# One core, four fused layers: the gate and hidden products of the last layer as seven block products per pair of halves

## The chip, the core and the metric

The kernel runs on one core of a Trainium2 chip. The metric is the device time of one execution in microseconds (us), lower is better. The engines are TensorE (PE, its weight loads PEld), VectorE (DVE), ScalarE (ACT), GpSimd (POOL) and SyncE (SP); here SP only issues DMAs. Each engine takes its instructions strictly in the order written, and waits on semaphores where the program says so.

## What is computed

The input x is 32 sequences of 128 tokens with 512 features (one sequence is one tile of 128 x 512), and cond, 128 numbers per sequence. Four layers follow:

```
x = layernorm(x) * w + b, plus tanh(cond @ lin_w.T + lin_b), again * w + b
x = x + act_quant((h @ up_val.T) * gelu(h @ up_gate.T)) @ ternary(down_w).T     h = x * (cond scale) * rms(x)
x = x + adapter of the sequence: relu(x @ Wd + bd) @ Wu + bu                  Wd, Wu made from cond
x = x + a_alpha * attention(gamma * rms(x) + beta)                           16 heads of 32
u = gamma * rms(x) + beta                                                    512 features
x = x + f_alpha * ((silu(u @ gate_w.T) * (u @ hidden_w.T)) @ out_w.T + out_b)  gate_w, hidden_w: 2048 x 512
```

All products but that with the ternary weights are made to fp32 accuracy: each operand is split into a rounded "hi" part and the rest "lo", and a product is three matmuls (hi hi, hi lo, lo hi) into the same PSUM bank.

## The kernel before

There are three stages, each a program per engine, written out by hand; the order on an engine is the order of the lines.

**Stage A** (`phase_a`, L196) does the first two layers, one tile after the other. `features` (L636) makes per-sequence numbers on PE; `rows_first`, `conditions`, `rows_last` (L464 to L481) on DVE finish them, ACT stores three rows per sequence to DRAM (L452) and loads one back as `shift` (L456). SP starts with all loads in one go (L322 to L335): small ones, x, the up weights (four blocks of 2 MB), the first two of four blocks of the down weights. Each up block is split by ACT (`weights_hi`, L385) and DVE (`weights_lo`, L513). In the rounds of tiles 0 and 1, DVE also sums the magnitudes of the down weights (`magnitude`, L486) and makes them ternary (`ternary`, L501); the first product with them (`down`, L684) waits for the last.

**Stage B** (`phase_b`, L728) does the adapter and the attention, in rounds; a round has work of four neighbouring tiles, so that the last rounds, 31 to 33, only finish. It takes `fill` functions by which stage C puts its first work between B's lines. Rounds 31, 32 and 33 are given out by C (`first_rounds`, L1255): in 31 come the squares of C's first four tiles, in 32 their transposes, and so on, until the first `u` is there.

**Stage C** (`phase_c`, L1213) is the last layer. Its 32 tiles go in eight groups of 512 tokens. All gate and hidden weights are split once, in the first group, and stay in SBUF (`w_hi`, `w_lo`, L1221). For a group, the loop over 16 blocks j of 128 features of the 2048 does: gate block, 4 chunks x 3 matmuls into one bank; hidden block, 12 matmuls into another (L1586 to L1593); then `down` (L1566) of the block before, 4 tiles x 3 matmuls, summed over j in four banks. A matmul here has 128 x 128 stationary numbers and 512 columns. ACT takes the silu of the gate bank (L1425), DVE multiplies it with the hidden bank (L1502), ACT and DVE split the result (L1433, L1504). The out weights of a block, `d_raw`, are loaded anew for each group and block (L1304), and split by ACT (L1428) and POOL (L1384); two buffers of each. The next group's tiles are prepared between the blocks: square (L1443), power (POOL, L1375, L1377), scaling (L1448), transposes (L1601), scale and bias (L1455, four per tile), split (L1461, L1536).

## Time and profile before

| what | us |
|---|---|
| three timed runs: median, lowest, highest | 2794.6, 2794.39, 2796.1 |
| the profiled execution: its own time | 2794.95 |
| its span, first to last instruction | 2793.1 |
| stage A: first product of tile 0, first product with the ternary weights, end about | 50.25, 111.60, 986 |
| stage C: first product, last product's result read | 1711.64, 2784.00 |
| mean granted TensorE clock | 0.983 of full speed |

A timeline row reads: start, duration, engine, line and operation, output and inputs, and in brackets how long the engine had been idle and what ended that. A row of the list of groups reads: line, engine, operation, output and inputs, count | busy us in all, mean ns of one | idle before. In a row of stretches come the length, busy us and count of each engine, the granted clock (1.00 is 2.4 GHz, 0.50 is 1.2 GHz), the share of the DMA engines and GB/s. A matmul's duration includes its drain; how fast matmuls follow each other is read from their starts.

### The profile page before, as it was taken

The page shows a single profiled execution, that of the slowest core. Times are in us where ns is not written, and L with a number is a line of the kernel's source. Part 1 is how long each engine was busy: PE and PEld are TensorE (multiplying, and loading weights), DVE is VectorE, ACT ScalarE, POOL GpSimd, SP SyncE. Part 2 cuts the span into 40 slices and gives each one's busy share as a digit, 9 for nine tenths or more (in the row PEclk, how much of TensorE's full clock was granted, in tenths as well). Part 3 has the DMA queues.
Part 4 walks back from the last instruction along what each step waited for, and adds up shares of the span by engine and source line. Part 5 has one row for each costly group of instructions (what it writes and reads, how often), then busy time and mean ns, then how long its engine had stood idle before and what let it go on. Part 6 is the DMA issues. An engine that isn't in the chain of part 4 may idle for free.

```text
span 2793.1 us, 36667 instructions
## 1 busy us (share of the span) xinstructions
PE 2680.1 (96%) x13265; PEld 2062.3 (74%) x13296; DVE 1227.4 (44%) x2035; ACT 1028.6 (37%) x1915; POOL 709.3 (25%) x698
## 2 busy tenths in 40 slices
PE   4899999999999979999999998999999999999998
PEld 3666677676677757777777776888888888888887
DVE  4743444434444457766777774322222222222222
ACT  3122222222222156666666664433232323333221
POOL 1111121211112244444444432212121121121112
PEclk7999999999999989999999998999999999999999
DMA  6456666566663221121111113212212121121221
GB/s 250 111 141 164 166 163 164 140 170 162 162 158 72 92 90 57 57 75 56 56 56 66 65 65 117 76 50 68 67 55 72 61 69 65 57 76 45 88 71 46
DMA packets 293235, 268.33 MB, mean 96 GB/s; under 512 B 210352, under 2 KB 210352, under 8 KB 291184
## 3 DMA queue, kind: packets, MB, share of 16 engines
q1 hardware_dynamic: 292704, 265.82, 33.1%
q8 instruction: 87, 1.43, 0.2%
q10 hardware_dynamic: 400, 0.72, 0.1%
q14 instruction: 44, 0.36, 0.0%
HBM read 207.57 MB, written 42.14 MB: 89 GB/s over the span
## 4 chain that ended last, share of the span: by engine, by line
PE 76%; issue 10%; POOL 5%; DVE 3%; DMA 3%; ACT 2%; SPq 0%; POOLq 0%; DVEq 0%; ACTq 0%
PE bank L135 22%; PE bank L137 22%; PE bank L136 22%; PE bank L691 4%; PE bank L679 2%; POOL b_prob L868 2%; PE bank L1104 2%; POOL b_x_bu L878 1%; DMA c_d_raw<-in_out_t 1%; PE bank L1179 1%; POOL b_x L893 1%; PE bank L1601 1%; DMA a_hq_t<-a_h_q 0%; PE bank L669 0%; PE bank L1142 0%
## 5 line engine op out<-in xcount | busy, mean ns | idle before, releaser
L135 PE MATMUL bank<-a_up_hi,a_h_hi 128*128 128x512 f32 x1024 | 416.7, 407 | 8.2 <-DVE a_h_lo L541 3.7
L135 PE MATMUL bank<-c_u_hi,c_w_hi 128*128 128x512 f32 x1024 | 403.7, 394 | 0.0
L137 PE MATMUL bank<-a_up_hi,a_h_lo 128*128 128x512 f32 x1024 | 402.1, 393 | 0.0
L137 PE MATMUL bank<-c_u_hi,c_w_lo 128*128 128x512 f32 x1024 | 401.2, 392 | 0.0
L136 PE MATMUL bank<-c_u_lo,c_w_hi 128*128 128x512 f32 x1024 | 401.1, 392 | 0.0
L136 PE MATMUL bank<-a_up_lo,a_h_hi 128*128 128x512 f32 x1024 | 400.9, 392 | 0.0
L1502 DVE TENSOR_TENSOR c_prod<-bank,c_prod 128x512 f32<-128x512 f32 x128 | 88.5, 692 | 642.3 <-PE bank L137 642.3
L1384 POOL TENSOR_TENSOR c_d_lo<-c_d_raw,c_d_hi 128x512 fp32r<-128x512 f32 x128 | 164.6, 1286 | 780.0 <-ACT c_d_hi L1428 780.0
L523 DVE TENSOR_TENSOR a_hidden<-bank,a_hidden 128x512 f32<-128x512 f32 x128 | 88.4, 691 | 472.5 <-PE bank L137 472.5
L135 PEld LDWEIGHTS bank<-a_up_hi,a_h_hi 128*128 128x128 f32 x1024 | 193.6, 189 | 102.9 <-issue 53.7
L395 ACT ACTIVATE a_hidden<-bank 128x512 f32<-128x512 f32 x128 | 76.5, 597 | 439.2 <-PE bank L137 427.9
L1425 ACT ACTIVATE c_prod<-bank 128x512 f32<-128x512 f32 x128 | 76.5, 598 | 432.2 <-PE bank L137 431.2
L137 PEld LDWEIGHTS bank<-a_up_hi,a_h_lo 128*128 128x128 f32 x1024 | 193.5, 189 | 42.4
L137 PEld LDWEIGHTS bank<-c_u_hi,c_w_lo 128*128 128x128 f32 x1024 | 192.0, 187 | 43.5
L136 PEld LDWEIGHTS bank<-c_u_lo,c_w_hi 128*128 128x128 f32 x1024 | 192.1, 188 | 42.2
L135 PEld LDWEIGHTS bank<-c_u_hi,c_w_hi 128*128 128x128 f32 x1024 | 192.1, 188 | 42.2
L136 PEld LDWEIGHTS bank<-a_up_lo,a_h_hi 128*128 128x128 f32 x1024 | 193.9, 189 | 37.9
L136 PE MATMUL bank<-c_d_lo,c_s_hi 128*128 128x512 f32 x512 | 199.8, 390 | 0.0
L135 PE MATMUL bank<-c_d_hi,c_s_hi 128*128 128x512 f32 x512 | 199.6, 390 | 0.0
L137 PE MATMUL bank<-c_d_hi,c_s_lo 128*128 128x512 f32 x512 | 199.4, 389 | 0.0
L868 POOL TENSOR_TENSOR b_prob<-b_prob,b_inv 128x512 f32<-128x512 f32 x128 | 133.1, 1041 | 147.6 <-DVE b_inv L1042 147.5
L1433 ACT ACTIVATE c_s_hi<-c_prod 128x512 fp32r<-128x512 f32 x128 | 80.6, 630 | 239.6 <-DVE c_prod L1502 239.6
(188 smaller groups left out, 4574.2 us busy)
## 6 DMA issues: line engine op xcount, KB each, us to landing
a_ring<-in_gen_t SPq DMA_DIRECT2D x128, 512.0 KB, 4.6
c_d_raw<-in_out_t SPq DMA_DIRECT2D x128, 256.0 KB, 2.9
gen_dram<-a_stage SPq DMA_DIRECT2D x128, 128.0 KB, 5.0
a_x<-in_x SPq DMA_DIRECT2D x32, 256.0 KB, 4.3
a_raw_up_raw<-in_up_t SPq DMA_DIRECT2D x4, 2048.0 KB, 19.3
x_dram<-a_x SPq DMA_DIRECT2D x32, 256.0 KB, 3.0
b_first_adapter<-gen_dram SPq DMA_DIRECT2D x16, 512.0 KB, 3.8
b_adapter<-gen_dram SPq DMA_DIRECT2D x16, 512.0 KB, 3.8
```

What stands on the lines that cost most here:

```text
L135: nc.tensor.matmul(out, a[0], b[0], start=first, stop=False)
L136: nc.tensor.matmul(out, a[0], b[1], start=False, stop=False)
L137: return nc.tensor.matmul(out, a[1], b[0], start=False, stop=last)
L395: nc.scalar.activation(hidden[:, j * 512:(j + 1) * 512], gate_bank[j % 2][:, :], ACT.Gelu)\
L523: nc.vector.tensor_tensor(part, val_bank[j % 2][:, :], part, ALU.mult).then_inc(s["hid"], 1)
L679: done = nc.tensor.matmul(gen_bank[j * NT:(j + 1) * NT, :].rearrange("b (k i) -> b k i", k=2 * GK), cond[:, :], ring[:, :, j * GI:(j + 1) ...
L691: done = nc.tensor.matmul(y_bank[:, :], hq_t[:, f, :], g.down_q[:, f, :], start=(f == 0), stop=(f == Q - 1))
L868: nc.gpsimd.tensor_tensor(prob[c % 2][:, :, :], prob[c % 2][:, :, :], inv[c % 2][:, :].unsqueeze(2).to_broadcast([P, HC, P]), ALU.mult)\
L1384: nc.gpsimd.tensor_tensor(d_lo[j % 2][:, :], d_raw[j % 2][:, :], d_hi[j % 2][:, :].bitcast(F32), ALU.subtract).then_inc(s["d_lo"], 1)
L1425: nc.scalar.activation(prod[:, :], b_gate[:, :], ACT.Silu).then_inc(s["silu"], 1)
L1433: nc.scalar.activation(s_hi[j % 2][:, :], prod[:, :], ACT.Copy).then_inc(s["s_hi"], 1)
L1502: nc.vector.tensor_tensor(prod[:, :], b_hid[:, :], prod[:, :], ALU.mult).then_inc(s["prod"], 1)
```

## The change

**Stage C.** The tiles go in four sets of eight (1024 tokens), each of two halves of 512 tokens. Write a feature block's weights as a 2 x 2 matrix (rows: gate, hidden; columns: the first and second 256 input features) and a set's u as another (rows: those 256 features; columns: the two halves). The 2 x 2 product is made by seven block products (A11 B11, A12 B21, S2 T2, S1 T1, S3 T3, A22 T4, S4 B22; S and T are sums and differences of blocks) in place of eight. One block product is 2 chunks x 3 matmuls of 512 columns, `term` in the diff. A unit u is one feature block of one set: seven terms into three banks. Between terms ACT copies a bank out three times (`copy`), and DVE adds the copies to other banks (`add_gate1`, `add_hidden2`, `add_gate2`). The result of the first half of tokens goes to `down` in the next unit, that of the second half is kept in SBUF (`s2`) and all 16 of its downs follow in one run at the set's end.

The weight sums S are made by POOL in set 0 (`combine_w`, four 128 x 256 operations), split by ACT (128 x 1792) and DVE, and stored to DRAM (`keep_w`); sets 1 to 3 load the splits back, 1.83 MB a unit (`load_w`, four DMAs), and for the first two units of a set during the run of downs. POOL also takes the second product of a unit (`second`) and, in two stretches of a set, out_b * alpha + residual (`residual`, four 128 x 256 operations for a tile). The buffers of d, and of s, are three in the run of downs and two before it. Of the next set's u, the differences T and the splits (`difference`, `upper`, `lower`, 128 x 1024) are made at the end of the units and in the run of downs.

**The end of stage B.** Five rounds, 29 to 33, are now given out. The squares of C's first eight tiles lie in rounds 29 and 30, their transposes, scaling and scale-and-bias in round 31 (`extra`), differences and splits in round 32, the lo part of the first weights after round 33.

**Stage A.** SP loads up block 0 and x of tile 1, then waits for the first `shift` before blocks 1 to 3. DVE does `token_stats` and `rows_first` first and `conditions` later; ACT does block 1's hi part before the first square; the magnitudes go from DVE to ACT; mean and ternary weights come after the second multiply of tile 1's round; the matmul that sums over partitions comes after `up(t, 1)`.

The diff, cut to its core:

```diff
-LAST_ROUNDS = NT - 1
+LAST_ROUNDS = NT - 3
...
-        for j in range(2):
-            sp.dma_start(up_raw[:, j, :, :, :], a["up_t"][j, :, :, :, :]).then_inc(g.landed[j], 16)
-        load_x(Tile(0, 1))
-        for j in range(2, J):
+        for j in range(J):
+            if j == 1:
+                load_x(Tile(0, 1))
+                sp.wait_ge(s_shift[0], 16)
             sp.dma_start(up_raw[:, j, :, :, :], a["up_t"][j, :, :, :, :]).then_inc(g.landed[j], 16)
...
+        def magnitude(k):
...
+            act.wait_ge(g.parts[k], 16)
+            nc.scalar.activation(g.down_q[:, part, :].rearrange("p q d -> p (q d)"),
+                                 down_raw[k % 2][:, :, :].rearrange("p q d -> p (q d)"), ACT.Abs,
+                                 accum_out=w_sum[:, k:k + 1]).then_inc(s_wsum, 1)
...
+            multiply(t, 1)
             if t.i == 1:
+                mean()
+                dve.wait_ge(s_wq, 4)
+                dequantize(p)
+                ternary(0)
                 ternary(1)
-            multiply(t, 1)
...
+        last.sync(rounds[1], lambda: [load_x(n) for n in range(6, 10)])
+        for n in range(10, 14):
+            load_x(n)
+        sp.wait_ge(last.s["v_ps"], NT)
+        load_raw(0)
+        for n in range(14, 16):
+            load_x(n)
...
         for e in range(SETS):
             for j in range(Q):
+                if e and 1 <= j < Q - 1:
+                    load_w(u + 1)
+                if j or e:
+                    load_down(k + 1)
...
+                if e == 0 and j + 1 < Q:
+                    if j + 2 < Q:
+                        load_raw(j + 2)
...
+                    keep_w(j + 1)
...
     def _(pool):
...
             for j in range(Q):
+                u, k = Q * e + j, 2 * Q * e + j
+                if j:
+                    second(u - 1)
+                down_lo(k)
+                if e == 0 and j + 1 < Q:
+                    combine_w(j + 1)
+                if e + 1 < SETS and 1 <= j <= 8:
+                    rstd(8 * (e + 1) + j - 1)
+                if 5 <= j < 9:
+                    residual(2 * e, j - 5)
+            for j in range(Q):
+                if j == 0:
+                    down_lo(2 * Q * e + Q)
+                    second(Q * e + Q - 1)
+                if j + 1 < Q:
+                    down_lo(2 * Q * e + Q + j + 1)
+                if 9 <= j < 13:
+                    residual(2 * e + 1, j - 9)
...
     def _(act):
...
+                if j:
+                    hidden_hi(k - 1)
...
+                copy(u, 0, p1s)
+                if more and 1 <= j <= 8:
+                    square(8 * (e + 1) + j - 1, junk[:, :])
+                if j:
+                    silu(u - 1, g2, "c12", "silu2")
+                copy(u, 1, u2s)
+                silu(u, g1, "c11", "silu1")
+                if more and 2 <= j <= 9:
+                    adapt(8 * (e + 1) + j - 2)
+                copy(u, 2, u3s)
+                if e == 0 and j + 1 < Q:
+                    weights_hi(j + 1)
...
     def _(dve):
...
+                if j:
+                    hidden_lo(k - 1)
+                if e and j == 0:
+                    for q in range(4):
+                        scale(2 * e - 1, q)
+                    for q in range(4):
+                        finish(2 * e - 1, q)
+                add_gate1(u)
+                add_hidden2(u)
+                if e == 0 and j + 1 < Q:
+                    weights_lo(j + 1)
...
+                multiply(u)
+                add_gate2(u)
+            hidden_lo(2 * Q * e + Q - 1)
+            hidden_lo(2 * Q * e + Q)
+            for j in range(Q):
+                k = 2 * Q * e + Q + j
+                if j == 0:
+                    for q in range(4):
+                        scale(2 * e, q)
+                if j + 1 < Q:
+                    hidden_lo(k + 1)
+                if j in (1, 2):
+                    for q in (2 * j - 2, 2 * j - 1):
+                        finish(2 * e, q)
+                if more and 1 <= j < 10:
+                    combos(e + 1, j + 1)
...
     def _(pe):
...
+        def term(u, m, n, to, first):
...
+            for c in range(2):
+                part = slice(c * P, (c + 1) * P)
+                pairs = ((w_hi, u_hi), (w_hi, u_lo), (w_lo, u_hi))
+                for i, (w, x) in enumerate(pairs):
+                    done = nc.tensor.matmul(to[:, :], w[u % 2][:, m, part], x[n][:, c, :], start=first and c + i == 0,
+                                            stop=c == 1 and i == 2, skip_group_check=not first)
...
+                if u:
+                    pe.wait_ge(s["prod"], u)
+                term(u, A11, B11, b_x, True).then_inc(s["xz"], 1)
...
+                term(u, A12, B21, b_z, True).then_inc(s["xz"], 1)
+                if e + 1 < SETS and 2 <= j <= 9:
+                    transpose(8 * (e + 1) + j - 2)
+                pe.wait_ge(s["cp"], 3 * u + 1)
+                term(u, S2, T2, b_x, False).then_inc(s["xz"], 1)
...
+                term(u, S1, T1, b_y, True).then_inc(s["y"], 1)
+                pe.wait_ge(s["cp"], 3 * u + 2)
+                term(u, S3, T3, b_x, False).then_inc(s["xz"], 1)
+                if j:
+                    down(k - 1)
+                pe.wait_ge(s["cp"], 3 * u + 3)
+                term(u, A22, T4, b_x, False).then_inc(s["xz"], 1)
+                pe.wait_ge(s["c22"], u + 1)
+                term(u, S4, B22, b_y, False).then_inc(s["y"], 1)
+            for j in range(Q - 1, 2 * Q):
+                down(2 * Q * e + j)
```


## Rows read from the trace of the kernel before

**Rows 1.** The page: busy time by engine; chain that ended last.

```profile
PE 2680.1 (96%) x13265; PEld 2062.3 (74%) x13296; DVE 1227.4 (44%) x2035; ACT 1028.6 (37%) x1915; POOL 709.3 (25%) x698
...
PE 76%; issue 10%; POOL 5%; DVE 3%; DMA 3%; ACT 2%; SPq 0%; POOLq 0%; DVEq 0%; ACTq 0%
```

**Rows 2.** Stretches: start of A, end of B, stage C.

```profile
0.00:50.20 50.20, 13.24 (x50) 8.32 (x50) 14.68 (x17) 15.16 (x14) 7.00 (x18) 0.65 0.76 295
50.20:117.80 67.60, 57.55 (x218) 43.64 (x220) 57.62 (x70) 15.21 (x25) 11.72 (x14) 0.86 0.34 101
...
1658.80:1680.30 21.50, 20.02 (x132) 15.65 (x129) 15.55 (x29) 13.43 (x26) 8.62 (x13) 1.00 0.35 123
1680.30:1711.60 31.30, 20.56 (x110) 14.07 (x109) 15.84 (x27) 15.32 (x33) 8.16 (x7) 0.73 0.09 26
1711.60:2784.00 1072.40, 1070.96 (x4721) 874.26 (x4720) 280.00 (x384) 331.16 (x623) 219.37 (x193) 1.00 0.22 69
```

**Rows 3.** Timeline, ACT in stage C: starts of two neighbouring blocks, twice.

```profile
2594.69 0.60 ACT L1425 ACTIVATE c_prod<-bank 128x512 f32<-128x512 f32 x1 [3.55 <-PE bank L137]
...
2603.03 0.60 ACT L1425 ACTIVATE c_prod<-bank 128x512 f32<-128x512 f32 x1 [2.12 <-PE bank L137]
...
2759.52 0.60 ACT L1425 ACTIVATE c_prod<-bank 128x512 f32<-128x512 f32 x1 [4.08 <-PE bank L137]
...
2767.68 0.60 ACT L1425 ACTIVATE c_prod<-bank 128x512 f32<-128x512 f32 x1 [4.08 <-PE bank L137]
```

**Rows 4.** Groups of instructions on POOL, DVE and ACT.

```profile
L1384 POOL TENSOR_TENSOR c_d_lo<-c_d_raw,c_d_hi 128x512 fp32r<-128x512 f32 x128 | 164.6, 1286 | 780.0 <-ACT c_d_hi L1428 780.0
...
L859 POOL TENSOR_TENSOR b_adapter<-b_adapter,b_late_base 128x1024 f32<-128x1024 f32 x16 | 38.6, 2414 | 44.0 <-DMA b_adapter<-gen_dram 44.0
...
L1504 DVE TENSOR_TENSOR c_s_lo<-c_prod,c_s_hi 128x512 fp32r<-128x512 f32 x128 | 100.8, 787 | 106.9 <-ACT c_s_hi L1433 106.9
...
L1502 DVE TENSOR_TENSOR c_prod<-bank,c_prod 128x512 f32<-128x512 f32 x128 | 88.5, 692 | 642.3 <-PE bank L137 642.3
...
L1494 DVE TENSOR_TENSOR c_w_lo<-c_raw_w_raw,c_w_hi 128x1024 fp32r<-128x1024 f32 x16 | 19.5, 1218 | 0.0
...
L1433 ACT ACTIVATE c_s_hi<-c_prod 128x512 fp32r<-128x512 f32 x128 | 80.6, 630 | 239.6 <-DVE c_prod L1502 239.6
...
L1415 ACT ACTIVATE c_w_hi<-c_raw_w_raw 128x1024 fp32r<-128x1024 f32 x16 | 16.7, 1049 | 0.8 <-DMA c_raw_w_raw<-in_ffn_w 0.8
...
L1455 ACT ACTIVATE c_ada<-bank,keep_cond_f 128x128 f32<-128x128 f32 x112 | 41.7, 451 | 0.0
```

**Rows 5.** Timeline, DVE and POOL in stage C near 1893 us.

```profile
1893.28 1.36 DVE L1504 TENSOR_TENSOR c_s_lo<-c_prod,c_s_hi 128x512 fp32r<-128x512 f32 x1 [1.49 <-ACT c_s_hi L1433]
...
1892.80 1.29 POOL L1384 TENSOR_TENSOR c_d_lo<-c_d_raw,c_d_hi 128x512 fp32r<-128x512 f32 x1 [6.04 <-ACT c_d_hi L1428]
```

**Rows 6.** DMA: a stretch of stage A's first loads; issues of weight loads.

```profile
10.00:15.00 5.00, 3.79 (x22) 2.32 (x20) 0.00 (x0) 0.97 (x2) 0.62 (x1) 0.98 1.02 436
...
c_raw_w_raw<-in_ffn_w SPq DMA_DIRECT2D x16, 512.0 KB, 4.9
```

**Rows 7.** Timeline, DVE and PE where stage C begins.

```profile
1711.85 0.69 DVE L1091 TENSOR_TENSOR b_y_alpha<-bank,b_alpha 128x512 f32<-128x512 f32 x1 [5.20 <-PE bank L137]
...
1711.64 0.39 PE L135 MATMUL bank<-c_u_hi,c_w_hi 128*128 128x512 f32 x1
```

**Rows 8.** Timeline of stage A's start on ACT, POOL, PE; one DVE group.

```profile
23.36 0.40 ACTq L452 DMA_DIRECT2D row_dram<-a_early_row_out  x1
...
39.18 1.26 POOL L374 TENSOR_TENSOR a_x<-a_x,a_shift 128x512 f32<-128x512 f32 x1 [14.04 <-DMA a_shift<-row_dram]
...
50.25 0.80 PE L135 MATMUL bank<-a_up_hi,a_h_hi 128*128 128x512 f32 x1 [3.70 <-DVE a_h_lo L541]
...
111.60 6.17 PE L691 MATMUL bank<-keep_down_q,a_hq_t 128*128 128x512 bf16 x15 [5.51 <-DVE keep_down_q L511]
...
L488 DVE TENSOR_REDUCE a_quant<-a_early_down_raw 128x1 f32<-128x2048 f32 x4 | 9.0, 2270 | 0.0
```

More of the change, by code:

```diff
@@ L990, in body @@
             exp(v, 3)
+            extra(7)
             fill(2)
@@ new lines, in phase_c, with put @@
+    SETS, HALF = NT // 8, 4 * P
+    KH = 2 * P
+    at = last.at
+    def put(name, where, shape, dtype=F32):
+        return Plan(nc, where, "c")(name, shape, dtype)
+    wf = put("wf", at["wt_hi"], [P, 8, KH])
+    behind = at["wt_hi"] + 8192
+    out_b, junk = put("out_b", behind, [P, D]), put("junk", behind + 6144, [P, D])
+    u_hi = [put(f"u_hi{i}", at["wt_hi"] + 16384 + i * 4096, [P, 2, HALF], F32R) for i in range(6)]
+    u_hi.append(put("u_hi6", at["q_s"], [P, 2, HALF], F32R))
+    u_lo = [put(f"u_lo{i}", at["wt_lo"] + 16384 + i * 4096, [P, 2, HALF], F32R) for i in range(7)]
@@ new lines, in phase_c @@
+    d_lo.append(d_lo2)
+    d_raw = [parts("d_raw0", [P, D]), put("d_raw1", behind + 2048, [P, D]), put("d_raw2", behind + 6144, [P, D])]
+    s_split = Plan(nc, at["v_s0"], "c")
+    s_hi = [s_split(f"s_hi{i}", [P, HALF], F32R) for i in range(2)]
+    s_lo = [s_split(f"s_lo{i}", [P, HALF], F32R) for i in range(2)]
+    s_hi.append(s_hi2)
+    s_lo.append(s_lo2)
+    res_at = Plan(nc, at["q_hi0"], "c")
+    res = [res_at(f"res{q}", [P, D]) for q in range(4)]
+    w_hi = [put(f"w_hi{i}", at[f"k_hi{i}"], [P, 7, KH], F32R) for i in range(2)]
@@ new lines, in phase_c @@
+    w_lo = [put(f"w_lo{i}", at[f"k_lo{i}"], [P, 7, KH], F32R) for i in range(2)]
+    bias = [put(f"bias{i}", at[f"k_hi{i}"] + 7168, [P, D // 2]) for i in range(2)]
+    s2_at = [Plan(nc, at["shifted0"], "c"), Plan(nc, at["x3_0"], "c"), Plan(nc, behind + 4096, "c")]
+    s2 = [s2_at[0 if j < 9 else 1 if j < 15 else 2](f"s2_{j}", [P, HALF]) for j in range(Q)]
+    uf = [put(f"uf{i}", (at["y_alpha"] + 2048, at["ada_lo"] + 2048)[i // 2] + i % 2 * 4096, [P, 2, HALF])
+          for i in range(4)]
+    tm = put("tm", g.late_at, [P, 2, HALF])
@@ new lines, in phase_c, with slot, uses, prior @@
+    slots = [k % 2 if k % (2 * Q) < Q else (k - Q) % (2 * Q) % 3 for k in range(2 * Q * SETS)]
+    def slot(k):
+        return slots[k]
+    def uses(k):
+        return slots[:k + 1].count(slots[k])
+    def prior(k):
+        return max([i for i in range(k) if slots[i] == slots[k]], default=-1)
+    source = {B11: uf[0], B21: uf[2], B22: uf[3], T1: tm, T2: tm, T3: uf[1], T4: tm}
+    rounds = [Tile(0, t) for t in range(LAST_ROUNDS, NT + 2)]
+    s_in, in_left, s_raw = g.a_again, 16, sem("c_raw")
@@ new lines, in store @@
+        def store(h, q):
+            sp.wait_ge(s["yx"], 4 * h + q + 1)
+            sp.dma_start(out[h * 4 + q, :, :], al[q][:, :]).then_inc(s_stored[q], 16)
+        for n in range(2):
+            sp.wait_ge(last.stored[n], 16 * 4)
+        sp.wait_ge(last.s["adp"], 1)
+        for n in range(2):
+            load_x(n)
+        last.sync(rounds[0], lambda: [load_x(n) for n in range(2, 6)])
+        last.sync(rounds[1], lambda: [load_x(n) for n in range(6, 10)])
+        for n in range(10, 14):
+            load_x(n)
@@ new lines, in uppers, with first_adapt @@
+        def uppers(i):
+            for n in ((0, 1), (2, 3), (4, 5), (6,))[i]:
+                upper(0, n)
+            if i == 3:
+                act.wait_ge(last.s["score"], (NT - 1) * C)
+                weights_hi(0)
+        def first_adapt(i):
+            adapt(i)
+        last.scalar(rounds[0], squares_at(0))
+        last.scalar(rounds[1], squares_at(4))
+        last.scalar(rounds[2], extra=first_adapt)
+        act.wait_ge(last.s["v_ps"], NT)
+        last.scalar(rounds[3], uppers)
@@ new lines, in finish, with first_combos @@
+        def finish(h, q):
+            dve.wait_ge(s["ya"], 4 * h + q + 1)
+            nc.vector.tensor_tensor(al[q][:, :], al[q][:, :], res[q][:, :], ALU.add).then_inc(s["yx"], 1)
+        def first_combos(i):
+            for n in ((0, 1, 2), (3, 4, 5, 6), (7, 8, 9, 10), ())[i]:
+                combos(0, n)
+        for t in rounds[:2]:
+            last.vector(t)
+        last.vector(rounds[2], extra=normalize)
+        dve.wait_ge(last.s["v_ps"], NT)
+        dve.wait_ge(last.s["adp"], NT)
@@ L1605, in first_transpose @@
-        def first_transpose(q):
-            wait(pe, s["xn"], first, GROUP, q + 1)
-            if q == GROUP - 1:
-                wait(pe, s["ada"], first, GROUP, 1)
-            for c in range(C):
-                here = slice(c * P, (c + 1) * P)
-                done = nc.tensor.transpose(b_first[q][:, here], x_first[q][:, here], g.ident[:, :])
-            done.then_inc(s["xnt"], 1)
-        last.tensor(first_rounds[0])
-        for what in ("q", "v", "k_lo"):
-            pe.wait_ge(last.s[what], NT)
@@ new lines, in down @@
+        def down(k):
+            pe.wait_ge(s["s_lo"], k + 1)
+            pe.wait_ge(s["d_lo"], k + 1)
+            for q in range(4):
+                if k % Q == 0 and k:
+                    pe.wait_ge(s["ya"], 4 * (k // Q - 1) + q + 1)
+                done = product3(nc, b_out[q][:, :], [x[slot(k)][:, q * P:(q + 1) * P] for x in (s_hi, s_lo)],
+                                [x[slot(k)][:, :] for x in (d_hi, d_lo)], k % Q == 0, k % Q == Q - 1)
+            done.then_inc(s["out"], 1)
+        for t in rounds[:2]:
+            last.tensor(t)
```

775 lines of the change are left out of this document (402 added, 373 removed).

## Prediction

> **What bounds the kernel now.** I read the busy times and the chain of waits first, then stretches stage by stage, then single rows. PE is busy 96% of the span, and the chain that ended last runs on PE for three quarters of it [rows 1]. In stage C nothing else can matter: in 1072.4 us PE is busy 1070.96 at full clock, with ACT at 31%, DVE at 26%, POOL at 20% [rows 2]. So a matmul that goes away there saves its pitch, as long as the other engines keep up, and they have never been asked to. PE has room in two other places: the first 50 us (busy 13.24) with the 68 us after them (57.55), and the end of B, where the two stretches have PE idle 1.5 and 10.7 us [rows 2].
>
> The sum is made against the profiled execution, 2794.95 us (span 2793.1); the runs' median, 2794.6, is the same within 0.35. Differences under 0.2% (5.6 us) can't be told from no change.
>
> **What it saves.** A block takes 8.16 or 8.34 us, with 24 up and 12 down matmuls, and odd and even groups differ [rows 3]. If every matmul of the first kind had one pitch, 8.16 / 36 = .2267; the slower blocks put .18 on 24 up matmuls, .2342; mean .2304. Seven products for eight is 42 up matmuls a unit for 48, 384 fewer of 3072: 384 x .2304 = -88.5. Should the new ones all run at .2267 or .2342, the 2688 left move the sum by -10 or +10. Four tiles fewer are transposed inside C, some .5 each: -2. Together **-90.5**.
>
> The Trainium skill ("TensorE: Matmul & The Clock Gate", "Back-to-back issue gap") gives N/2.4 + 2.5 ns, 215.7 ns at 512 columns; by it the saving is 82.8 and the sum 6 us later. The rows here are slower than it, and the rows decide.
>
> **What it adds in set 0.** Sizes that are new come from slopes. POOL takes 1.29 for 512 and 2.41 for 1024 columns, so .72 for 256; DVE .69 (the short ones of L1504) and 1.22, so 2.0 for 1792; ACT .63 and 1.05, so 1.68 for 1792 [rows 4]. A unit is 42 x .2304 + 12 x .2267 = 12.4. In one, POOL does `second` 1.3, `down_lo` 1.3, `combine_w` 2.9; they start behind the second silu and end about 9.2 into the unit, ACT's hi part follows (1.68), then DVE's lo part (2.0), and behind that on DVE waits `multiply` (.69), for which the next unit's first term waits. Only the seventh term, 1.4, covers it. I get .9 a unit in the eight units in which ACT and POOL also prepare tiles, .55 in the six others: 10.5, plus 2 for DVE and POOL in each other's way: **+12.5**, between 0 (POOL early) and 30 (2 us each). The first unit has no unit before it to make its successor's weights: raw load (512 KB takes 4.9 [rows 6]), combine, hi, lo, multiply: **+2.9**. Weights stored and loaded again, 1.83 MB a unit, I cost at nothing: the loads ran at 436 GB/s [rows 6], so 4.2 us against 12.4; without that cover each of 48 units would wait. Copies (three of .6 on ACT) and adds (three of .69 on DVE) lie beside terms of other banks: nothing, and a few tenths a unit if ACT is late.
>
> **Set ends and starts.** The run of downs begins behind multiply, hi, lo and the PE drain, 3.0 against the seventh term's 1.4: 1.65; and 16 downs later in each set `scale` must free the banks, .95. Four sets: **+10.4** (6 to 14). The next set's first unit has scale and finish ahead of its first add on DVE: .9 x 3, **+2.7**.
>
> **The runs of downs.** Each step is 2.72 of PE, and carries `down_lo` (POOL, 1.29) and `hidden_lo` (DVE, .69); nine steps a set also a difference or a lo part (1.22), two steps two `finish` (1.38), four a `residual` (4 x .72 = 2.9). Do POOL and DVE run beside each other? At 1893.28 DVE's L1504 took 1.36, beginning in POOL's 1.29 of 1892.80 and ending .55 after it [rows 5]; alone it is .69, so .14 overlapped. L1502, which reads PSUM, has .692 in 128 calls, never disturbed; L1504's mean is .787 [rows 4]. Today such a meeting costs nothing, as half of each engine's time is free; in the runs nearly every operation meets. Put in series, a step is 1.98, with a combination 3.2 (.48 late), with finish too 4.6 (1.86), with a residual 4.9 (2.16, the one with both 3.4): 16.5 a set for three sets, 9.9 for the last, 59 in all. Three buffers let two steps be ahead (5.4 a set), and .14 x 25 pairs overlap (3.5): 7.6 x 3, and 2.5 in the last set: **+25**. Ends: nothing (no meeting: DVE and POOL alone both fit in 2.72 but for a few steps) and 59. Loads of the residual behind others on SP: **+1**.
>
> The Trainium skill ("SBUF — State Buffer", "SBUF: two separate sides") says that a DVE operation with two SBUF inputs and a GpSimd operation that reads SBUF hold their common port pair exclusively, whole instructions long. The row agrees but for .14 of overlap; by the rule, without it, this term is 12 larger and the time 2783.
>
> **The end of B.** Rounds 29 and 30 get eight squares: +3. In round 31 ACT is busy 13.4 of 21.5 [rows 2]; scale and bias of eight tiles are 32 x .451 = 14.4 [rows 4], while four squares and two weight splits go (about 4.6): 23 us of ACT in 21.5, and each transpose waits for the adapt before it, on an engine whose other work B's own PE steps wait for. Also SP issues the loads of tiles 6 and 7's second copy only after the wait for round 31's `v_ps` and the raw weights: +8. In round 32, DVE gets 11 x 1.22 = 13.4 and loses some 5, ACT 7 x 1.05; rounds 32 and 33 hold 31.3 us with DVE busy 15.8 [rows 2], but all must end before round 33: +9. Together **+20**, between 6 (it fills the 12 us in which PE is idle anyway) and 35. After the last round, DVE still does its L1091 (.69, at 1711.85 after PE had already gone over to C at 1711.64 [rows 7]) and then 2.0 of `weights_lo(0)`, before which no product can start: **+3**. The clock, .73 in the last stretch [rows 2], will be low longer: **+2**.
>
> **The start of A.** The row store goes at 23.36 since ACT waits for all of DVE's rows; tile 0 goes on at 39.18 when `shift` lands [rows 8]. Put ahead, the store can go near 12, and the two landings no longer share the queues with 6 MB of up weights: some 11 earlier for the first product of 50.25. Up blocks 1 to 3 then come behind it, 2 MB at 436 GB/s = 4.8 each [rows 6], about as fast as ACT and DVE split them. Four magnitudes of 2.27 leave DVE, for whose ternary weights PE idled 5.5 at 111.60 [rows 8]. Against that stand later blocks and an ACT that now splits and sums: **-13** (-18 to -5).
>
> **Sum:** -90.5 + 12.5 + 2.9 + 10.4 + 2.7 + 26 + 20 + 3 + 2 - 13 = -24; 2794.95 - 24 = **2771**.
>
> **Rivals.**
> 1. *The work beside PE is hidden.* The combinations find gaps in the runs of downs (cost 4 for 26), and B's end absorbs more (12 for 20): 2741. For it: the low shares of DVE, ACT and POOL in C [rows 2] and PE's idle time at B's end. Against: strict order on DVE, ACT and POOL.
> 2. *The runs of downs are bound by DVE and POOL in turn*, slower. One mechanism: hidden_lo, combinations and down_lo in series, and look-ahead of no use since the late engine uses it up in the first steps and never gets ahead again: 59 for 25, so 2805. It decides from a loss of some 54 in the four runs together, .8 a down matmul group. For it: L1504 doubled [rows 5]. Against: it was one meeting, most L1504 stay near .69. The skill's rule of the port pair, named above, stands behind it.
> 3. *It doesn't do what it says:* the new up matmuls, whose stationary blocks come from buffers that are rewritten each unit, or copies that are late by .2 each, take a sixth of the saving: 48 units x 3 copies x .2 = 29, about 2800, no change. Little speaks for it, as readers start .2 after the next product begins here and each copy has a term of 1.4 or more as cover.
>
> **Chances.** Forecast .53 (its own range 2752 to 2791), rival 1 .27, rival 2 .14, rival 3 .06. The forecast case lies within 0.2% with .05. Rival 2 splits .12 slower, .02 within; rival 3 .04 within, .02 slower. Faster: .27 + .48 = .75; within 0.2%: .05 + .02 + .04 = .11; slower: .14. The range takes in rival 1 with some of its lower side, 2735, and rival 2, 2806.
>
> **What would show it.** Block products: the pitch of c_u matmuls .227 to .234, 2688 of them. Set 0: units near 13.3, later ones near 12.5; PE waiting on the product at a unit's start. Runs of downs: near 53 us for 17 where 46.2 is PE alone, with DVE's lo parts beyond .69; near 46 is rival 1, near 61 rival 2. B's end: the first product of C near 1723 (1711.64, plus 25, less 13). Stage A: first product near 39. I am wrong if units in sets 1 to 3 are well over 12.4 (rival 3), or if B's end costs over 35.

## The result, and the profile after

The changed kernel takes 2804.84 us (median of seven runs, 2801.17 to 2808.99), the kernel before 2793.65 (seven runs): ratio 1.0041, interval 1.0029 to 1.0053. It is slower, by 11 us or .4%, where -24 was forecast. The profiled execution of the changed kernel is its quickest, 2801.17 (span 2799.3, 6.2 longer than the span of [rows 1]'s execution); traces are compared with traces, medians with medians.

The page of the changed kernel, busy time and chain that ended last [rows 1]:

```profile
PE 2633.5 (94%) x12912; PEld 1994.9 (71%) x12912; DVE 1359.6 (49%) x2147; ACT 1159.6 (41%) x2107; POOL 928.7 (33%) x945
...
PE 67%; issue 11%; POOL 10%; DVE 5%; DMA 3%; ACT 3%; SPq 1%; POOLq 0%; DVEq 0%; ACTq 0%
```

PE is busy 47 us less and the span is longer: the time went into waits, and POOL's share of the chain doubled. Stretches of the changed kernel (columns as in [rows 2]): two of stage A, the last four rounds of B (30 to 33), stage C:

```profile
0.00:50.20 50.20, 23.82 (x91) 16.87 (x92) 21.27 (x21) 18.13 (x16) 15.85 (x20) 0.73 0.76 296
50.20:117.80 67.60, 54.33 (x224) 40.09 (x223) 44.16 (x66) 22.10 (x34) 13.13 (x16) 0.90 0.37 120
1630.60:1651.90 21.30, 21.14 (x134) 16.30 (x133) 14.84 (x26) 15.80 (x34) 10.51 (x17) 1.00 0.26 78
1651.90:1684.70 32.80, 23.38 (x146) 18.03 (x145) 18.26 (x33) 18.83 (x45) 5.53 (x7) 0.95 0.30 89
1684.70:1712.50 27.80, 11.79 (x73) 7.46 (x71) 24.18 (x30) 15.20 (x22) 10.89 (x10) 0.80 0.07 19
1712.50:1726.20 13.70, 6.97 (x32) 4.52 (x32) 3.99 (x5) 1.21 (x3) 4.32 (x3) 0.62 0.05 19
1726.20:2790.00 1063.80, 1016.86 (x4320) 807.77 (x4320) 406.32 (x488) 443.26 (x781) 422.45 (x429) 0.99 0.51 179
```

Where the 6.2 us come from is read between four marks that both traces have: POOL's sum `b_x` of the first and of the 28th tile of stage B, C's first product, and the last product. In the kernel before, the two sums (timeline, POOL):

```profile
1053.70 1.31 POOL L893 TENSOR_TENSOR b_x<-b_x,b_y_alpha 128x512 f32<-128x512 f32 x1 [3.35 <-DVE b_y_alpha L1091]
...
1638.61 1.30 POOL L893 TENSOR_TENSOR b_x<-b_x,b_y_alpha 128x512 f32<-128x512 f32 x1 [3.35 <-DVE b_y_alpha L1091]
...
2783.57 0.39 PE L137 MATMUL bank<-c_d_hi,c_s_lo 128*128 128x512 f32 x1
```

and in the changed one, all four:

```profile
1044.22 1.28 POOL L900 TENSOR_TENSOR b_x<-b_x,b_y_alpha 128x512 f32<-128x512 f32 x1 [3.40 <-DVE b_y_alpha L1114]
...
1630.64 1.29 POOL L900 TENSOR_TENSOR b_x<-b_x,b_y_alpha 128x512 f32<-128x512 f32 x1
...
1726.23 0.76 PE L1808 MATMUL bank<-c_u_hi,c_w_hi 128*128 128x512 f32 x1 [2.92 <-DVE c_w_lo L1689]
...
2789.81 0.40 PE L138 MATMUL bank<-c_d_hi,c_s_lo 128*128 128x512 f32 x1
```

| stretch | before | after | difference | forecast |
|---|---|---|---|---|
| start and stage A, to the first sum | 1053.70 | 1044.22 | -9.5 | -13 |
| B, first to 28th sum | 584.91 | 586.42 | +1.5 | 0 |
| end of B, to C's first product [rows 7] | 73.03 | 95.59 | +22.6 | +25 |
| stage C, first to last product | 1071.93 | 1063.58 | -8.3 | -36 |

The forecast column adds up the prediction's terms for each stretch (end of B: 20 + 3 + 2). Outside stage C the sum was right within 4 us a stretch, and within 3 us in all; stage C is 28 short. There, the starts of units are read from ACT's first copy, as blocks were in [rows 3] (timeline, ACT: two neighbours of set 0, the last copy of set 1 and the first of set 2, two neighbours of set 2):

```profile
1802.83 0.60 ACT L1569 ACTIVATE c_p1s<-bank 128x512 f32<-128x512 f32 x1 [1.15 <-PE bank L1808]
1816.70 0.60 ACT L1569 ACTIVATE c_p1s<-bank 128x512 f32<-128x512 f32 x1 [1.15 <-PE bank L1808]
...
2199.54 0.60 ACT L1569 ACTIVATE c_p1s<-bank 128x512 f32<-128x512 f32 x1 [1.42 <-PE bank L1808]
2272.41 0.60 ACT L1569 ACTIVATE c_p1s<-bank 128x512 f32<-128x512 f32 x1 [0.43 <-PE bank L1808]
...
2424.59 0.60 ACT L1569 ACTIVATE c_p1s<-bank 128x512 f32<-128x512 f32 x1 [1.44 <-PE bank L1808]
2437.16 0.60 ACT L1569 ACTIVATE c_p1s<-bank 128x512 f32<-128x512 f32 x1 [1.42 <-PE bank L1808]
```

An undisturbed unit is 12.55 us in the mean of two, 54 matmuls of .2323; 12.4 was reckoned. What the 384 matmuls fewer save is the time of the 4608 matmuls before (64 x 8.16 + 64 x 8.34 = 1056) less that of the 4224 now (x .2323 = 981): 75, not 88.5. A unit of set 0 is 13.87. From set 1 to set 2 it is 72.9 us, while a unit and 17 downs of 12 matmuls come to 59.9: 13 us lost at every such place (12.9 to 14.0 at the three), 52 in all with the starts of sets (.9 each) and the last run (9), where 39 was reckoned. With 15.6 in set 0 (below) and 2 for the transposes, 75 + 2 - 52 - 15.6 = 9.4 won, near the 8.3 that the marks show. In the run at 2200 us, the waits of PE over .5 (timeline, PE):

```profile
2212.02 0.50 PE L136 MATMUL bank<-c_d_hi,c_s_hi 128*128 128x512 f32 x1 [1.38 <-DVE c_s_lo L1695]
...
2215.96 0.47 PE L136 MATMUL bank<-c_d_hi,c_s_hi 128*128 128x512 f32 x1 [0.88 <-DVE c_al L1725]
...
2228.86 0.50 PE L136 MATMUL bank<-c_d_hi,c_s_hi 128*128 128x512 f32 x1 [1.00 <-DVE c_s_lo L1695]
...
2252.29 0.76 PE L136 MATMUL bank<-c_third_d_hi,c_third_s_hi 128*128 128x512 f32 x1 [3.27 <-POOL c_third_d_lo L1475]
2252.86 0.63 PE L137 MATMUL bank<-c_third_d_lo,c_third_s_hi 128*128 128x512 f32 x1
2253.28 0.63 PE L138 MATMUL bank<-c_third_d_hi,c_third_s_lo 128*128 128x512 f32 x1
...
2257.97 0.43 PE L137 MATMUL bank<-c_d_lo,c_s_hi 128*128 128x512 f32 x1
...
2265.19 0.47 PE L136 MATMUL bank<-c_third_d_hi,c_third_s_hi 128*128 128x512 f32 x1 [1.68 <-POOL c_third_d_lo L1475]
```

The wait of 3.27 costs twice: until 2257.97 the matmuls behind it start .43 apart, the lower clock level (1.2 GHz; granted .50 from 2252 to 2258), some 13 matmuls x .2 = 2.6 us. In the runs of the four sets the granted clock is at that level for 6.8, 6.8, 3.4 and 3.4 us, in the first three behind a wait of 3.25 to 3.27, in the last behind one of 2.0. POOL at that place:

```profile
2245.34 2.86 POOL L1489 TENSOR_TENSOR c_bias<-c_al,c_out_b 128x256 f32<-128x256 f32 x2
2248.17 2.31 POOL L1493 TENSOR_TENSOR c_res<-c_res,c_bias 128x256 f32<-128x256 f32 x2
2250.44 1.71 POOL L1475 TENSOR_TENSOR c_third_d_lo<-c_d_raw,c_third_d_hi 128x512 fp32r<-128x512 f32 x1
2252.11 1.41 POOL L1489 TENSOR_TENSOR c_bias<-c_al,c_out_b 128x256 f32<-128x256 f32 x2
```

A residual step (four operations of 128 x 256) that was reckoned at 2.9 took 5.1 while DVE worked on its last combination and three low parts of s, and `c_third_d_lo`, for which PE waits, stands behind it. The next step's first half, with DVE idle, took 1.41 where this one's took 2.86.

### The profile page after: what moved, and what is told of

The parts are those of the page before. It is cut to its first block, busy times and chain, and to the rows that moved or that the text cites. A ratio compares the mean times of both kernels' runs of the same rounds, so it can differ in the third digit from the quotient of the medians.

```text
span 2799.3 us, 36514 instructions
## 1 busy us (share of the span) xinstructions
PE 2633.5 (94%) x12912; PEld 1994.9 (71%) x12912; DVE 1359.6 (49%) x2147; ACT 1159.6 (41%) x2107; POOL 928.7 (33%) x945
## 4 chain that ended last, share of the span: by engine, by line
PE 67%; issue 11%; POOL 10%; DVE 5%; DMA 3%; ACT 3%; SPq 1%; POOLq 0%; DVEq 0%; ACTq 0%
PE bank L1808 19%; PE bank L136 13%; PE bank L138 12%; PE bank L137 12%; PE bank L696 4%; PE bank L684 2%; PE bank L1127 2%; POOL b_prob L875 2%; POOL c_wf L1468 1%; POOL c_d_lo L1475 1%; POOL c_bias L1489 1%; DMA c_d_raw<-in_out_t 1%; POOL b_x_bu L885 1%; PE bank L1205 1%; POOL c_res L1493 1%
## 5 line engine op out<-in xcount | busy, mean ns | idle before, releaser
L1808 PE MATMUL bank<-c_u_hi,c_w_hi 128*128 128x512 f32 x896 | 358.7, 400 | 16.5 <-DVE c_g L1713 8.1
L1808 PE MATMUL bank<-c_u_lo,c_w_hi 128*128 128x512 f32 x896 | 355.0, 396 | 0.0
L1808 PE MATMUL bank<-c_u_hi,c_w_lo 128*128 128x512 f32 x896 | 354.6, 396 | 0.0
L531 DVE TENSOR_TENSOR a_hidden<-bank,a_hidden 128x512 f32<-128x512 f32 x128 | 88.5, 691 | 476.9 <-PE bank L138 476.9
L1479 POOL TENSOR_TENSOR c_s<-c_s,c_g 128x512 f32<-128x512 f32 x64 | 82.9, 1296 | 518.9 <-ACT c_g L1573 518.9
L1808 PEld LDWEIGHTS bank<-c_u_hi,c_w_hi 128*128 128x128 f32 x896 | 169.4, 189 | 63.2 <-DVE c_w_lo L1689 10.3
L1808 PEld LDWEIGHTS bank<-c_u_hi,c_w_lo 128*128 128x128 f32 x896 | 169.5, 189 | 39.8
L136 PE MATMUL bank<-c_d_hi,c_s_hi 128*128 128x512 f32 x432 | 174.5, 404 | 17.1 <-DVE c_s_lo L1695 10.2
L1475 POOL TENSOR_TENSOR c_d_lo<-c_d_raw,c_d_hi 128x512 fp32r<-128x512 f32 x108 | 146.3, 1355 | 103.2 <-ACT c_d_hi L1580 103.2
L1708 DVE TENSOR_TENSOR c_s<-bank,c_u3s 128x512 f32<-128x512 f32 x64 | 44.3, 692 | 275.9 <-ACT c_u3s L1569 275.9
L138 PE MATMUL bank<-c_d_hi,c_s_lo 128*128 128x512 f32 x432 | 171.2, 396 | 0.0
L137 PE MATMUL bank<-c_d_lo,c_s_hi 128*128 128x512 f32 x432 | 170.8, 395 | 0.0
```

Of the source, the lines that this page charges most:

```text
L136: nc.tensor.matmul(out, a[0], b[0], start=first, stop=False)
L137: nc.tensor.matmul(out, a[0], b[1], start=False, stop=False)
L138: return nc.tensor.matmul(out, a[1], b[0], start=False, stop=last)
L531: nc.vector.tensor_tensor(part, val_bank[j % 2][:, :], part, ALU.mult).then_inc(s["hid"], 1)
L1475: nc.gpsimd.tensor_tensor(d_lo[n][:, :], d_raw[n][:, :], d_hi[n][:, :].bitcast(F32), ALU.subtract).then_inc(s["d_lo"], 1)
L1479: nc.gpsimd.tensor_tensor(s2[u % Q][:, :], s2[u % Q][:, :], g2[:, :], ALU.mult).then_inc(s["s2"], 1)
```

## The experiments

Ratios are to the kernel before, timed on the same chip beside each run; the changed kernel's is 1.0041. The runs come from three chips, on which the kernel before took 2789.1 to 2794.4, so runs are compared by ratio; a "point" below is a hundredth of it, 28 us.

| run | median | ratio | interval |
|---|---|---|---|
| stage A alone (`a_only`) | 2786.23 | .9972 | .9962 to .9982 |
| kernel before, equal places (`before_align`) | 2783.15 | .9963 | .9950 to .9976 |
| both of these (`before_plus`) | 2773.56 | .9942 | .9929 to .9956 |
| changed, equal places (`align`) | 2789.60 | .9987 | .9978 to .9997 |
| changed, equal within 256 bytes (`align128`) | 2786.80 | .9986 | .9977 to .9996 |
| changed, residual steps on DVE (`res_dve`) | 2781.34 | .9954 | .9941 to .9967 |
| `align` and `res_dve` (`both`) | 2767.16 | .9908 | .9893 to .9923 |
| changed, sums first (`comb_first`) | 2792.90 | 1.0001 | .9992 to 1.0011 |
| changed, end of B (`bend`) | 2798.38 | 1.0016 | 1.0007 to 1.0025 |
| all four (`all`) | 2748.96 | .9840 | .9826 to .9853 |
| `all`, B's places too (`all_pad`) | 2745.21 | .9844 | .9831 to .9858 |
| `all_pad`, more at B's end (`all2`) | 2739.74 | .9827 | .9814 to .9841 |

### Stage A alone

The function `phase_a` of the changed kernel in the kernel before, no other line.

> The kernel before with stage A alone taken from the change (loads, order on DVE and ACT, magnitudes); stages B and C and all their addresses as before. In the changed kernel's trace the first product came 11.0 earlier (39.26 for 50.25) and stage B's first softmax product on POOL 9.8 earlier. If stage A's part is worth what that shows and nothing later gives it back, this kernel is 9 to 13 us faster than before, about 2783; the forecast had -13. Rival: the gain is given back in B, whose rounds then meet other DMA traffic; then less than 4 us are left.

Measured: -8.1, a little under the lower end. The first product stood at 39.87. The changed kernel's rows (timeline, ACT's queue, PE, ACT and DVE; [rows 8] before):

```profile
13.14 0.40 ACTq L464 DMA_DIRECT2D row_dram<-a_early_row_out  x1
...
39.26 0.80 PE L136 MATMUL bank<-a_up_hi,a_h_hi 128*128 128x512 f32 x1 [2.39 <-DVE a_h_lo L549]
...
80.79 1.89 ACT L395 ACTIVATE keep_down_q<-a_early_down_raw 128x2048 bf16<-128x2048 f32 x1
...
83.45 0.16 DVE L501 TENSOR_REDUCE a_quant<-bank 128x1 f32<-128x4 f32 x1 [3.94 <-PE bank L709]
...
101.94 6.41 PE L696 MATMUL bank<-keep_down_q,a_hq_t 128*128 128x512 bf16 x16 [5.24 <-DVE keep_down_q L519]
```

The store went 10.2 earlier and the first product 11.0. The wait in front of the first ternary product stayed, 5.24 for 5.51. Taking the magnitudes off DVE bought nothing there: the last of them ends on ACT near 82.7, and DVE, idle for 3.94, gets their sum at 83.45, only 1.2 us earlier than in the kernel before (84.67). That is the part of -13 that didn't come; an earlier place for the magnitudes on ACT wasn't tried.

### Places of the operands: the kernel before

```diff
+    sb.at += 64
     u_lo0 = sb("u_lo0", [P, C, T], F32R)
     u_hi, u_lo = [sb("u_hi0", [P, C, T], F32R), u_hi1], [u_lo0, u_lo1]
```

(and the four small `stats` to a gap, to make room.)

> The kernel before, with only the addresses of one of the two u buffers (hi and lo, and what lies behind them) moved by 64 bytes, so that they begin at the same place within 512 bytes as the weight buffers do. Theory of addresses: the even groups' matmuls take .2334 instead of .2267 because moving and stationary operands begin at different places; with equal places every block takes 8.16, 64 blocks x .18 = 11.5 us less, about 2782. Rival: the pitch goes with the group or with what else runs in it, not with addresses; then the blocks of even groups stay at 8.34 and the time at that of before.

Measured: -11.2. Two neighbouring blocks of an even group (timeline, ACT, 8.34 in [rows 3]):

```profile
2622.29 0.60 ACT L1426 ACTIVATE c_prod<-bank 128x512 f32<-128x512 f32 x1 [4.08 <-PE bank L137]
2630.45 0.60 ACT L1426 ACTIVATE c_prod<-bank 128x512 f32<-128x512 f32 x1 [4.08 <-PE bank L137]
```

8.16, and so in all groups; neighbouring c_u matmuls of the even groups go from .2333 to .2270. No instruction differs, so the place of u in SBUF against the place of the weights set the .2333.

### Places of the operands: the changed kernel

```diff
-    w_hi = [put(f"w_hi{i}", at[f"k_hi{i}"], [P, 7, KH], F32R) for i in range(2)]
-    w_lo = [put(f"w_lo{i}", at[f"k_lo{i}"], [P, 7, KH], F32R) for i in range(2)]
+    w_hi = [put(f"w_hi{i}", at[f"k_hi{i}"] + 384, [P, 7, KH], F32R) for i in range(2)]
+    w_lo = [put(f"w_lo{i}", at[f"k_lo{i}"] + 384, [P, 7, KH], F32R) for i in range(2)]
```

(the same 384 for `s_hi`, `s_lo`, `res`, `bias`, `u_hi6`.)

> The changed kernel, with its weight buffers, its s buffers and one of its u buffers (and what lies between) moved by 384 bytes, so that moving and stationary operands begin at the same place within 1024 bytes; no instruction is changed. In the changed kernel their matmuls take .2323 throughout, and .2287 in the third step buffers of the downs, whose two operands do begin at the same place. Theory of addresses: 4224 matmuls x (.2323 - .2267) = 24 us less, units of 12.54 become 12.25, time about 2781. Rival: the pitch comes from weight buffers that are rewritten in each unit or from the denser traffic of other engines; then units stay at 12.54 and the time within 3 us of 2805.

> As the run align, but moved by 128 bytes instead of 384: moving and stationary operands then begin at the same place within 256 bytes, and 256 apart within 512 (but for one of the fourteen u buffers). If places within 256 bytes decide, as the 64 apart of the kernel before would allow, matmuls take .2274 and units 12.24 as in align, time 2788 to 2792. If it takes places within 512 or 1024, they stay at .2323, units at 12.54, time near 2805.

Measured: .54 and .55 points under the changed kernel, 15 us, with units of 12.24 in both, so the theory's unit came (12.25) and not its 24 us. The run with 128 bytes (timeline, ACT):

```profile
2430.80 0.60 ACT L1569 ACTIVATE c_p1s<-bank 128x512 f32<-128x512 f32 x1 [1.36 <-PE bank L1808]
2443.04 0.60 ACT L1569 ACTIVATE c_p1s<-bank 128x512 f32<-128x512 f32 x1 [1.36 <-PE bank L1808]
```

Places equal within 256 bytes are enough here. The pitch is .2274 by the starts of 2527 neighbouring pairs, .2267 by the unit. The 24 us didn't come because set 0's units (13.87 still) and the runs (72.9 to 73.3 from set to set, with 384 bytes) are set by other engines, which a shorter pitch only meets sooner.

### The residual steps of the runs, on DVE

```diff
-                if 9 <= j < 13:
-                    residual(2 * e + 1, j - 9)
...
+                if 10 <= j < 14:
+                    residual(2 * e + 1, j - 10)
```

(the second on DVE, with the same four operations.)

> The changed kernel, with the four residual steps in each run of downs given to DVE behind its last combination (four operations of about .4 a tile, steps 10 to 13), instead of POOL (.72 and up each, steps 9 to 12); the residual steps beside the units stay on POOL. Theory that these residual steps hold up the low parts of d on POOL: the stalls of 3.3 and 1.7 and the matmuls at half clock behind them go, some 6 us in each of four runs, so -18 to -28, about 2782; from set to set 67 to 68 us instead of 73 to 74. Rival: the runs are bound by DVE and POOL taking turns, whoever does the work; DVE then holds up the low parts of s instead, and less than 6 us are won.

Measured: -23.5, 67.8 to 68.6 from set to set. The last run, which has no combinations, keeps only the 1.38 and .88 of its start; the other three keep 1.0, .9 and 1.2 besides. The same run of downs, as a stretch (PE, PEld, DVE, ACT, POOL, clock), first in the changed kernel and then here:

```profile
2200.00:2271.00 71.00, 62.74 (x251) 48.19 (x251) 43.86 (x40) 28.41 (x46) 41.17 (x35) 0.95 0.49 163
```

```profile
2200.00:2266.00 66.00, 60.25 (x251) 46.02 (x250) 53.26 (x64) 28.46 (x45) 31.86 (x18) 1.00 0.54 179
```

The clock is 1.00 for .95: without the long wait it doesn't fall. DVE and POOL together are as busy as before (85 us) and PE waits less, so "DVE and POOL in turn, whoever does the work" falls as the whole cause: what held PE was the residual steps ahead of `d_lo` on POOL. The edit changed their engine and, by one step, their place; the same steps on POOL, but behind the low parts that PE needs, were not tried, so the order alone isn't shown.

### Both

> The changed kernel with both edits that won time alone: operands at equal places (15 us won alone) and the residual steps of the runs on DVE (23.5 won alone). If the two are independent causes, 38.5 us less than the changed kernel, and some 4 more, since the runs are now bound by PE and so get the shorter pitch too: 2762 to 2766. Rival: what is left of the runs is DVE's and POOL's turn-taking, which a faster PE only meets sooner; then the runs keep their 68 us from set to set and the time is 2768 to 2772.

Measured: 2767.2, just past the first range and just short of the rival's; by ratios .87 + .54 = 1.41 points expected, 1.33 found, within the intervals. The two causes are independent, with little or nothing on top: the runs, at 66.9 to 67.6 from set to set, nearly keep their 68, as the rival said.

### Sums first, in set 0

```diff
+                if e == 0 and j + 1 < Q:
+                    combine_w(j + 1)
                 if j:
                     second(u - 1)
                 down_lo(k)
-                if e == 0 and j + 1 < Q:
-                    combine_w(j + 1)
```

> The changed kernel with one order changed on POOL in set 0: the weight sums of the next unit come before the second product and the low part of d, not behind them. Theory: units of set 0 take 13.6 to 13.9 us for 12.55 (12.98 with transposes) because the chain sums, hi, lo, multiply begins 2.6 late behind those two; with the raw weights already there it begins after the third copy on ACT instead, .7 earlier, units of 13.0, 7 to 10 us less: 2795 to 2798. Rival: the single raw buffer sets the pace (loaded only after the lo part of the unit before, 3 us to land); then POOL only waits in another place, units stay within .2 and the time within 3 us of 2805.

Measured: .40 points, 11 to 12 us, more than expected (8.0 between the two traces). Units of set 0 (timeline, ACT):

```profile
1814.03 0.60 ACT L1569 ACTIVATE c_p1s<-bank 128x512 f32<-128x512 f32 x1 [1.16 <-PE bank L1808]
1826.99 0.60 ACT L1569 ACTIVATE c_p1s<-bank 128x512 f32<-128x512 f32 x1 [1.16 <-PE bank L1808]
```

12.96 for 13.87, about the 12.98 of other sets: the order on POOL was the bound, the single raw buffer isn't.

### The end of B

```diff
-            for n in ((0, 1, 2), (3, 4, 5, 6), (7, 8, 9, 10), ())[i]:
+            for n in ((0, 1, 2), (3, 4, 5, 6), (7,), ())[i]:
                 combos(0, n)
...
-        last.vector(rounds[4])
-        weights_lo(0)
+        last.vector(rounds[4], last_combos)
```

(`last_combos`: three combinations ahead of the last `o_lo`, `weights_lo(0)` behind it; x loads 14 and 15 ahead of the wait for `v_ps`.)

> The changed kernel with three moves at the end of stage B: the last two x loads ahead of the wait for the raw weights; the last three combinations of u from round 32 to the start of round 33, where DVE idles 4.7 us; the lo part of the first weights beside the last projection. Nothing is left out. Theory that B's end costs time because of what stands on the queues ahead of B's own chain: PE idled 3.1 for the x load, 9.1 in front of POOL's product whose DVE sums stood behind four combinations of 1.6 to 1.7, and 2.9 for the lo part; 3 + 5 + 2.9 = 11 us less, 2791 to 2797. Rival: the end of B is bound by the scale-and-bias steps on ACT (32 x .375) and the chain of B itself, and the moved work only stalls the next link: less than 4 us.

Measured: .25 points, 6.5 to 7 us, between the two. The waits for x (3.1 to 1.4) and for the lo part (2.9 to 1.1) shrank; that of 9.05 became 8.40. POOL and PE there:

```profile
1706.70 1.04 POOL L875 TENSOR_TENSOR b_prob<-b_prob,b_inv 128x512 f32<-128x512 f32 x1 [7.17 <-DVE b_inv L1057]
1707.70 4.91 POOL L1466 TENSOR_TENSOR c_wf<-c_wf 128x256 f32<-128x256 f32 x4
1712.57 2.25 POOL L900 TENSOR_TENSOR b_x<-b_x,b_y_alpha 128x512 f32<-128x512 f32 x1
1714.78 2.03 POOL L875 TENSOR_TENSOR b_prob<-b_prob,b_inv 128x512 f32<-128x512 f32 x1
...
1716.86 1.11 PE L1127 MATMUL bank<-keep_ident,b_prob 128*128 128x128 f32 x4 [8.40 <-POOL b_prob L875]
```

DVE's sums for that last product were done at 1710.9, but POOL was still in the four weight sums, then in `b_x`, both beside DVE's work on u (2.25 and 2.03 for what takes 1.3 and 1.04 elsewhere). The theory had put this wait down to DVE's queue; the rows put it down to POOL's.

### All four, and beyond

> The changed kernel with all four edits: equal places, residual steps on DVE, sums first, the moves at the end of B. Sum of the parts as expected: 38.5 + 4 + 8 + 11, and 3 more as set 0 then follows the shorter pitch: about 2741, clearly faster than the kernel before (2794). If set 0 or B's end have other bounds, up to 19 less is won: 2760.

> The kernel with all four edits, and 96 bytes left free ahead of stage B's buffers, so that B's projections of ada begin at the same place within 512 bytes as their weights. In the kernel before, these 1152 matmuls took .2297 (places 64 apart within 256); in the changed kernel, whose removed and added small buffers moved everything by 160 bytes, they take .2344. Theory of addresses: .2267 to .228, 7.5 to 9 us of PE's time in B, of which 4 to 9 show, as PE is busy 97% there: 2740 to 2745. Rival: what counts for C's operands doesn't for B's; then no change from 2749.

> The kernel of the run all_pad with B's end mended further: the first weight sums on POOL from round 32 to round 33 (behind the last softmax product, where they stood ahead of it: the product ran at 1714.8 though its sums were done at 1710.9), the hi part, four combinations and three hi parts of u with them, three combinations behind the last round; the first hi part of d behind the second copy, as the first copy waited 3.1 for d's load. Theory that POOL's queue sets B's end: the wait of 8.4 shrinks to 4 or 5, that of 3.1 goes, that of 5.8 halves: 8 to 10 us less than all_pad, 2731 to 2737. Rival: the chain hi, lo of the first weights, now later, becomes what C's first product waits for (3 to 5 us), and less than 4 us are won.

> The kernel before with the change's stage A and with equal places for its even groups: eight block products, no other part of the change. It tells what the seven products are worth once both kernels have what costs nothing. If the two parts add up (8.1 and 11.2 won alone), 2773 to 2776; the kernel with seven products and all four edits took 2749, so some 25 us would be left for the products of the 88 counted. If A's gain was given back in part by the even groups' transposes or loads, 2780.

`all`: the single gains add up to 1.33 + .40 + .25 = 1.98 points, found 2.01; the time, 2749, lies between the two that were expected, since `both` and the end of B had won less than their sums. `all_pad`: B's projections went from .2344 to .2310 (means of 960 neighbouring pairs), half of what was looked for, and the ratio didn't move: a miss. Intervals of .13 points to either side leave room for the 4 us (1152 x .0034) that this pitch could give at most. `all2` moved the first weight sums behind POOL's last softmax product:

```diff
-        last.gpsimd(rounds[3], lambda: combine_w(0))
-        last.gpsimd(rounds[4])
+        last.gpsimd(rounds[3])
+        last.gpsimd(rounds[4], lambda: combine_w(0))
```

(with them, the hi part and part of u's combinations to round 33, and the first `down_hi` behind the second copy.) PE's wait there, and C's first product:

```profile
1703.29 0.66 PE L1128 MATMUL bank<-keep_ident,b_prob 128*128 128x128 f32 x4 [2.69 <-POOL b_prob L876]
...
1713.29 0.47 PE L1834 MATMUL bank<-c_u_hi,c_w_hi 128*128 128x512 f32 x1 [1.31 <-DVE b_y_alpha L1115]
```

2.69 for 8.40, so POOL's queue it was. The moved combinations have their part in it, as `b_x` and the softmax product now run at 1.26 and 1.04; the two aren't separated. C's first product is 8 us earlier than in `all_pad` (1721.31). The traces differ by 7.2 us and the medians by 5.5, between the theory's 8 to 10 and the rival's 4; the ratios' intervals overlap. This version beats both kernels: 2739.7, ratio .9827. `before_plus` (.58 points won, .65 by its two parts) tells what the seven products are worth: two edits without them give .9942, `all` .9840, one per cent, some 28 us of the 88 counted.

## Why the prediction was wrong

Wrong was the sign, by the terms of stage C. The steps that failed are two: the mean pitch of .2304 for the new matmuls, which took .2323 (75 us saved for 88.5), and the residual of 2.9 a step in the runs of downs, which took 5.1 in front of what PE waits for (the runs cost 40 for 26). That the time is rival 2's 2805 is luck: its runs were to cost 59.

- **Saving, 88.5:** the count was right, the pitch mis-sized. The step "mean .2304", with -10 or +10 around it, took the two pitches of [rows 3] for a property of odd and even groups and asked nothing about the cause; and it left the downs at .2267, where they took .232. All 54 matmuls of a unit got near the worse pitch (.2333 in the trace before; the .2342 reckoned put all of the .18 on the up matmuls): 75 in place of 88.5. `before_align` and `align` show the cause, the places of the operands.
- **Runs of downs, 25 + 1, ends 13:** measured 52 for 39. The ends were right (1.38 and .88 for 1.65 and .95; .9 at the starts). The runs cost some 40. The term's step that failed is the residual at 2.9, with two steps of look-ahead ahead of it: the first took 5.1 beside DVE's work and ended, in three of the four runs, in a wait of 3.3 with the clock falling behind it, which the sum had nowhere. `res_dve` wins 23.5 of it.
- **Set 0, 15.4:** from the first copy to the 16th, 204.5 us, less 9.8 and 14 x 12.55 of matmuls and 3.4 of transposes, leaves 15.6. The sum is right partly by luck. The chain named was there, and `comb_first` shows its POOL link, but in the units from the third on it cost 7.5 for 12.5. The first two cost 8.1 for 2.9: six in the second, in which ACT, with copies of PE's banks to make, stood 3.91 in front of the load of a tile of x, which no term of the sum had (timeline, ACT; read from the trace, not tried alone):

```profile
1747.97 0.63 ACT L1528 ACTIVATE c_junk<-c_x_in 128x512 f32<-128x512 f32 x1 [3.91 <-DMA c_x_in<-x_dram]
```

- **End of B, 25:** 22.6. From one `b_x` sum to the next, rounds 31 and 32 take 32.71 and 27.83, 10.0 and 9.4 longer (8 and 9 forecast). Right in size; for round 32 the mechanism named, DVE's 13.4, is only part: POOL's weight sums, costed at nothing, stood in front of the softmax product, and the wait of 9.05 fell to 8.40 with three combinations moved and to 2.69 with the sums moved too.
- **Stage A, -13:** -9.5 in the trace, -8.1 alone; the wait of 5.5 for the ternary weights stayed, as the sum of the magnitudes came only 1.2 earlier.
- **Rule of the port pair.** DVE's L1695 averages 1.17 over its 64 operations on the second half's tokens, all in the runs (.68 in 64 others), POOL's L1475 1.42 over 63 in the runs (1.30 in 65 others). The Trainium skill ("SBUF — State Buffer", "SBUF: two separate sides") has the one that starts first hold the pair for the whole instruction and the other fully blocked. The trace agrees in kind, with the small overlap of [rows 5]; but in `res_dve` a POOL operation was kept waiting through several of DVE's (6.1 us, last section), and there the measurement decides. By the rule the forecast would have been 2783, nearer, still short.
- **Rival 3** had one thing right, a place that takes back part of the saving in every unit, but looked for it in late copies.

Only argued: that the median of the changed kernel lies 3.7 above its profiled execution because such executions scatter (its seven span 8 us). Open: what the rest of the runs' cost (some 17 us) comes from, and why the places of operands matter.

## What to carry to other kernels

Before costing a matmul at a mean of two pitches, find out which of two layouts has which, and lay out the new buffers like the better one: here, in stage C, moving and stationary operands at equal places modulo 256 bytes. When work is moved beside PE, price it by the order of the queue that it joins: what stands behind it, who waits for that, and how long it is in front when DVE and POOL get in each other's way. A wait of PE of 3.3 us cost up to 2.6 more here, at the lower clock.
